# Attention products of two key tiles in one run every second step, with the side work moved in between

### Which function is being tuned?

```python
# x: (8, 32, 32, 384); 12 heads of 32 channels, 20 group vectors per head
n = layernorm(x)
q, k, v = split(n @ W_qkv)                       # per head 1024 x 32
attn = softmax(q @ k.T * 32 ** -0.5)             # 1024 x 1024 per head
gw = softmax(q @ gp.T / softplus(t))             # 1024 x 20 per head
attn = attn * (gw @ gw.T)
attn = attn / (attn.sum(axis=query) + 1e-8)      # normalised over the queries, per key
x = x + (attn @ v) @ W_proj
t = layernorm(x)
x = x + gelu(t @ kron(c_fc_1, c_fc_2).T) @ kron(c_proj_1, c_proj_2).T
```

### Which lines change?

In every second step (odd s) the products with the values of two key tiles follow each other, and in the even steps there are none. In most even steps the side work stands between the group weights and the transposed scores, instead of at the end. SIDE is laid out anew so that nearly all the side work falls on even steps, and the dates of the group weight softmax move with it.

```diff
--- before.py
+++ after.py
@@ -34,6 +34,9 @@
 
 AV_LAG = 3
 
+
+AV_RUN = 2
+
 RING, COPIES, VALUES, G_SLOTS = 6, 3, 4, 2
 
 AV_PARTS = P // HEAD_DIM
@@ -68,24 +71,34 @@
     return tuple(first + i * steps // pieces for i in range(pieces))
 
 
+def every_other(first, steps, pieces=6):
+
+    return tuple(first + 2 * (i * steps // pieces) for i in range(pieces))
+
+
+def is_early(s):
+
+    return LAG < s < DRAIN + LAG and s % AV_RUN == 0 and (s - 1) % TT != 1
+
+
 
 
 SIDE = [
-    ("v", 0, 0, over(0, 3)), ("g", 0, 0, (3,)), ("g", 0, 1, (4,)), ("v", 0, 1, over(5, 3)),
-    ("lse", 0, 0, (8,)), ("q", 1, 0, over(8, 4)), ("q", 1, 1, over(12, 4)), ("logit", 1, 0, (16,)), ("lse", 1, 0, (17,)),
-    ("logit", 1, 1, (18,)), ("k", 1, 0, over(19, 3)), ("k", 1, 1, over(22, 3)), ("lse", 2, 0, (25,)),
-    ("v", 1, 0, over(26, 4)), ("g", 1, 0, (30,)), ("g", 1, 1, (32,)), ("lse", 3, 0, (33,)),
-    ("v", 1, 1, over(34, 4)), ("q", 2, 0, over(38, 3)), ("lse", 4, 0, (41,)),
-    ("q", 2, 1, over(42, 4)), ("k", 2, 0, over(46, 3)), ("lse", 5, 0, (49,)),
-    ("k", 2, 1, over(50, 4)), ("logit", 2, 0, (54,)), ("logit", 2, 1, (56,)), ("lse", 6, 0, (57,)),
-    ("v", 2, 0, over(58, 6)), ("g", 2, 0, (64,)), ("lse", 7, 0, (65,)), ("g", 2, 1, (66,)),
-    ("v", 2, 1, over(67, 6)), ("lse", 8, 0, (73,)),
-    ("proj", 0, 0, (74, 75)), ("proj", 0, 1, (76, 77)), ("proj", 0, 2, (78, 79)), ("lse", 9, 0, (81,)),
-    ("proj", 0, 3, (82, 83)), ("proj", 1, 4, over(84, 2, 4)), ("proj", 1, 5, over(86, 3, 4)), ("lse", 10, 0, (89,)),
-    ("proj", 1, 6, over(90, 3, 4)), ("proj", 1, 7, over(93, 3, 4)), ("lse", 11, 0, (97,)),
+    ("v", 0, 0, over(0, 3)), ("g", 0, 0, (3,)), ("g", 0, 1, (4,)), ("q", 1, 0, over(5, 3)),
+    ("lse", 0, 0, (8,)), ("q", 1, 1, over(8, 4)), ("logit", 1, 0, (12,)), ("v", 0, 1, over(13, 3)), ("logit", 1, 1, (16,)),
+    ("lse", 1, 0, (17,)), ("k", 1, 0, every_other(18, 2)), ("k", 1, 1, every_other(22, 2)), ("lse", 2, 0, (25,)),
+    ("v", 1, 0, every_other(26, 3)), ("g", 1, 0, (32,)), ("lse", 3, 0, (33,)), ("g", 1, 1, (34,)),
+    ("v", 1, 1, every_other(36, 3)), ("lse", 4, 0, (41,)), ("q", 2, 0, every_other(42, 2)),
+    ("q", 2, 1, every_other(46, 2)), ("lse", 5, 0, (49,)), ("k", 2, 0, every_other(50, 2)),
+    ("k", 2, 1, every_other(54, 2)), ("lse", 6, 0, (57,)), ("logit", 2, 0, (58,)), ("logit", 2, 1, (60,)),
+    ("v", 2, 0, every_other(62, 2)), ("lse", 7, 0, (65,)), ("g", 2, 0, (66,)), ("g", 2, 1, (68,)),
+    ("v", 2, 1, every_other(70, 2)), ("lse", 8, 0, (73,)),
+    ("proj", 0, 0, (74, 74)), ("proj", 0, 1, (76, 76)), ("proj", 0, 2, (78, 78)), ("proj", 0, 3, (80, 80)), ("lse", 9, 0, (81,)),
+    ("proj", 1, 4, (82, 82, 84, 84)), ("proj", 1, 5, (86, 86, 88, 88)), ("lse", 10, 0, (89,)),
+    ("proj", 1, 6, (90, 90, 92, 92)), ("proj", 1, 7, (94, 94, 96, 96)), ("lse", 11, 0, (97,)),
 ]
 
-GW_EXP, GW_SUM, GW_NORM = (0, 20, 58), (1, 21, 59), (2, 22, 60)
+GW_EXP, GW_SUM, GW_NORM = (0, 18, 62), (1, 19, 63), (2, 20, 64)
 
 FILL_TURNS = 6
 
@@ -885,20 +898,27 @@
                                    attn[:, j % RING, c * AV_W:(c + 1) * AV_W], start=(m == 0), stop=(m == TT - 1))
                 mm.then_inc(av_mm, 1)
 
+            def side_work(s):
+                for turn, (what, g, part, at) in enumerate(SIDE):
+                    for piece, its_step in enumerate(at):
+                        if its_step == s:
+                            side(turn, what, g, part, piece, len(at))
+
             for s in range(STEPS):
                 j = s - LAG
                 if 0 <= j < TILES:
                     group_weights(j)
-                if 0 <= j - AV_LAG < TILES:
-                    weigh_values(j - AV_LAG)
+                if 0 <= j - AV_LAG < TILES and (j - AV_LAG) % AV_RUN == AV_RUN - 1:
+                    for i in range(AV_RUN):
+                        weigh_values(j - AV_LAG - AV_RUN + 1 + i)
+                if is_early(s):
+                    side_work(s)
                 if 0 <= j + 1 < TILES:
                     transposed(j + 1)
                 for tile in s_at(s):
                     scores(tile)
-                for turn, (what, g, part, at) in enumerate(SIDE):
-                    for piece, its_step in enumerate(at):
-                        if its_step == s:
-                            side(turn, what, g, part, piece, len(at))
+                if not is_early(s):
+                    side_work(s)
 
             def project(t):
```

### What did one profiled run look like?

The page is one execution under the profiler, slowest core; times in us unless marked ns, Lnnn a source line. Parts: engine busy times, 40 slices in busy tenths (PEclk is TensorE's granted clock), DMA queues, the critical chain, the costliest instruction groups (busy, mean ns, idle before and its releaser), DMA issues.

```text
span 355.4 us, 6062 instructions; the slowest of 8 cores (343.1 to 355.4 us)
## 1 busy us (share of the span) xinstructions
PE 332.2 (93%) x1996; PEld 202.4 (57%) x1996; DVE 282.2 (79%) x512; ACT 256.7 (72%) x401; POOL 154.1 (43%) x322
## 2 busy tenths in 40 slices
PE   0799989999999999999999999999999999899993
PEld 0666866566665666666555656555665544335451
DVE  2846698999889988889999899999999777476343
ACT  1243599888889888887887988899888856434482
POOL 3660502445444622337454354354434454264263
PEclk9999699999999999999999999999999999995597
DMA  6937743041046340700526135070301200000013
GB/s 168 309 114 177 179 90 90 2 98 44 11 92 148 88 100 11 177 16 12 128 59 156 37 70 115 13 179 17 89 18 28 67 13 17 0 0 3 0 44 135
DMA packets 14383, 27.63 MB, mean 78 GB/s; under 512 B 3920, under 2 KB 9104, under 8 KB 14352
## 3 DMA queue, kind: packets, MB, share of 16 engines
q1 hardware_dynamic: 13408, 26.73, 31.0%
q10 hardware_dynamic: 944, 0.52, 0.6%
HBM read 5.25 MB, written 1.57 MB: 19 GB/s over the span
## 4 chain that ended last, share of the span: by engine, by line
PE 81%; DVE 7%; ACT 5%; issue 3%; DMA 3%; POOL 0%; SPq 0%; DVEq 0%; POOLq 0%; ACTq 0%
PE ps L852 16%; PE ps L884 14%; PE ps L871 12%; PE ps L833 11%; PE ps L775 5%; PE ps L783 4%; PE ps L708 3%; ACT neg_s L627 3%; DMA y<-x 3%; PE ps L942 3%; DVE attn L1115 2%; PE ps L954 2%; DVE neg_s L1104 2%; PE ps L807 2%; PE ps L921 2%
## 5 line engine op out<-in xcount | busy, mean ns | idle before, releaser
L627 ACT ACTIVATE neg_s<-neg_s,neg_max 128x1024 f32<-128x1024 f32 x96 | 110.5, 1152 | 36.6 <-DVE neg_s L1104 36.0
L1104 DVE TENSOR_SCALAR_CACHE_REDUCE neg_s<-ps 128x1024 f32<-128x1024 f32 x96 | 116.7, 1219 | 17.9 <-PE ps L833 16.2
L1115 DVE CUSTOM_DVE_ANT_0 attn<-ps,attn 128x1024 f32<-128x1024 f32 x96 | 117.0, 1218 | 10.6 <-ACT attn L611 7.5
L611 ACT ACTIVATE attn<-ps 128x1024 f32<-128x1024 f32 x96 | 97.1, 1011 | 8.2 <-PE ps L852 7.7
L471 POOL TENSOR_TENSOR crec<-csum,minus_one 128x1 f32<-128x1 f32 x96 | 52.6, 548 | 98.4 <-DVE csum L1115 98.2
L871 PE MATMUL ps<-gb_st,ga_st 96*128 96x512 f32 x192 | 70.8, 450 | 1.7 <-DVE csum L1115 1.5
L852 PE MATMUL ps<-q_st,k_st 98*128 98x512 f32 x192 | 70.6, 449 | 0.7 <-ACT attn L611 0.6
L884 PE MATMUL ps<-attn,vc 128*32 128x256 f32 x768 | 61.1, 391 | 1.3 <-POOL vc L480 1.3
L833 PE MATMUL ps<-k_st,q_st 96*128 96x512 f32 x186 | 60.8, 408 | 0.2
L852 PEld LDWEIGHTS ps<-q_st,k_st 98*128 98x128 f32 x192 | 28.7, 188 | 40.0 <-issue 25.9
L833 PEld LDWEIGHTS ps<-k_st,q_st 96*128 96x128 f32 x186 | 34.8, 192 | 8.8 <-DVE neg_s L1104 1.3
(11 more groups left out here) (108 smaller groups left out, 341.6 us busy)
## 6 DMA issues: line engine op xcount, KB each, us to landing
q_st<-q_hi SPq DMA_DIRECT2D x24, 128.0 KB, 2.3
k_st<-k_hi SPq DMA_DIRECT2D x24, 128.0 KB, 2.4
ga_st<-g_hi SPq DMA_DIRECT2D x24, 128.0 KB, 2.3
gb_st<-g_hi SPq DMA_DIRECT2D x24, 128.0 KB, 2.4
y<-x SPq DMA_DIRECT2D x4, 384.0 KB, 8.4
q_st<-q_lo SPq DMA_DIRECT2D x12, 128.0 KB, 2.4
k_st<-k_lo SPq DMA_DIRECT2D x12, 128.0 KB, 2.4
ga_st<-g_lo SPq DMA_DIRECT2D x12, 128.0 KB, 2.3
```

Source lines behind the costliest of these rows:

```text
L611: act.activation(attn[:, j % RING, :], wide(st_bank(j)), ACT.Exp).then_inc(st_exp, 1)
L627: act.activation(neg_s[:, s % COPIES, :], neg_s[:, s % COPIES, :], ACT.Exp, bias=neg_max[:, s:s + 1], scale=-1.0, accum_out=row_sum[:, s:s ...
L1104: dve.tensor_scalar(neg_s[:, s % COPIES, :], wide(s_bank(s)), -1.0, 3.4e38, ALU.mult, ALU.min, accum_out=neg_max[:, s:s + 1]).then_inc(s_m ...
L1115: dve.tensor_tensor_reduce(a, wide(gg_bank(j)), a, 1.0, 1e-8, ALU.mult, ALU.add, csum[:, j:j + 1]).then_inc(a_ok, 1)
```

### How fast was the old version?

| | |
|---|---|
| time, median of 3 (lowest to highest) | 357.5 us (357.06 to 357.61) |
| span of the profiled execution, slowest core | 355.4 us |
| spans of the eight cores | 343.1 to 355.4 us |
| TensorE matmuls, busy | 332.2 us (93%) |
| VectorE / ScalarE / GpSimd, busy | 282.2 (79%) / 256.7 (72%) / 154.1 us (43%) |
| share of TensorE in the chain that ended last | 81% |
| product with the values, L884 | 61.1 us in 96 tiles |
| VectorE, scores out of PSUM, L1104 | 1219 ns each, 96 times |
| VectorE, probabilities by group weights, L1115 | 1218 ns each, 96 times |
| ScalarE, exponentials, L627 and L611 | 1152 and 1011 ns each, 96 times each |

### What was predicted before the run?

TensorE was taken to bound the attention loop (busy 218.2 of 220 us). Of 14 us saved, 8 us with scores plus 2 us in the last 14 steps come back, less about 0.5 us: 348 us, range 342 to 355.

### Did it help?

Change in run time: +1.9%.

The changed kernel took 363.53 us (median of 4, 361.96 to 365.98) against 357.41 us: a ratio of 1.0187, 95% interval 1.0136 to 1.0238. It is slower by 6.1 us; the prediction said 348 us. Times in this document are medians of all executions of a kernel; the ratios leave out the few in which cores of one die ran at a lower clock and took longer.

A forecast was written before the change was run, and what follows sets the result against it.

The forecast's parts named there:

- the size of a saved visit: Values' column groups: entering and leaving cost 0.3 us beyond the products; 48 of 96 visits go, 14 us of TensorE.
- leaving: Transposed scores after the values: held TensorE 0.57 us against 0.46 for the scores, so 0.11 us per visit.
- how much of it comes back: Stretch with scores: about two thirds of 12 us kept, 8 us, as VectorE has only 18 us free.
- The path to a slower kernel: Even steps with two side work pieces exceed 3.2 us, pairs lengthen by 0.1 us, 361 us; chance of slower 0.11.
- The last 14 steps: End of the attention loop: all 2 us of saving kept, since VectorE is busy only 13.5 of 19 us there.

The follow-up runs named there:

- run 26: Not a label but a count: the kernel before, unchanged, executed 26 more times; 25 took 356.1 to 358.4 us, one took 351.64 us.

### Why was the prediction wrong?

- **The cause.** The kernel became 6.1 us slower because two tiles' products with the values now stand in one run between the group weights and the scores of an odd step, and that place lies on a closed chain: group weights, run, transposed scores, scores, VectorE's pass over the scores, VectorE's product, next odd group weights. With one tile in it, pairs of steps with little side work took 5.0 us; with two, 5.33 us, in the change and with the runs alone, on the old table and with the side work at the end. With those runs alone the loop (VectorE's passes over the scores from tile 14 to 94) took 3.9 us more, with the new table alone 2.2, with the whole change 5.1. With the side work at the end of the step, moving only the run behind the scores took the time from 363.8 to 350.8 us and the loop from 229.0 to 209.6 us. In the changed kernel itself moving the run alone left the loop at 223.5 us, since the side work ahead of the scores then lies on a second chain of the same length: the gain needs both out of the way.
- **Where the 6.1 us lie.** In the profiles (355.4 and 360.5 us, 5.1 apart) the loop gained 5.1 us: 1.0 in its first eight steps, 5.2 in its last 32, which have little side work, and 1.1 came back in the 40 between, which are full of it. In the last 32 the group weights waited 5.8 us for VectorE's product, and 0.8 before. Of the 5.2 us, 1.3 fall into the pair from scores 62, to which the new table's dates move 1.1 us of VectorE's sums out of the 40 steps. Outside the loop 0.9 us more in the last 14 steps and 1.0 us less behind them cancel; where the last 1.0 us between the medians lies is not shown.
- **What held: the size of a saved visit.** The prediction took 0.3 us for entering and leaving the column groups of the values, 14 us in all. In one pair after the change the run of two takes 1.00 us (two single ones 2 x 0.57), the group weights without a run behind them 0.46 (with one 0.63) and the transposed scores without a run ahead 0.54 (with one 0.57): 0.14 + 0.17 + 0.03 = 0.34 us. The sum was right; of its parts, leaving was put at 0.11 us and shows as 0.03 here. With run and side work both behind the scores the 40 steps full of side work took 105.1 us, against 111.9 before and 110.5 with the new table alone: 0.34 and 0.27 us less in each of 20 pairs. The loop took 8.9 us less than before there, near the 8 us that were credited to it. The Trainium skill, "TensorEngine Tiling (Array Packing)", section "Key Properties", says that changing the tiling mode drains TensorE; the trace fits it in that group weights hold it 0.17 us longer when column groups follow, but no run shows the drain by itself.
- **What failed: how much of it comes back in this order.** Of the 14 us, 12 fall into the loop; the prediction granted two thirds of them, on the ground that VectorE had 18 us free there. Free time of an engine was the wrong measure: it does not tell how long a closed chain is. Before, TensorE ran almost without a gap (busy 194.1 of the 195.6 us from scores 22 to 94), in pairs full of side work (up to 6.1 us) and in those with little (5.0 us). But in these the closed chain, added up from the starts in the trace, was already 4.93 us long, so in this order there was next to nothing to win, and the run put 0.43 us more into it (1.00 for 0.57). TensorE's busy time fell from 332.2 to 325.4 us, and its idle time ahead of the group weights rose from 1.7 to 10.0 us.
- **The path to a slower kernel** was named with nearly the right time (361 us), but blamed on heavy even steps with side work ahead of the scores, so the nearness is chance. With the run ahead of the scores, that place of the side work won 5.4 us of the loop: 223.6 us with it and 229.0 with the side work at the end.
- **The last 14 steps**, which have no scores (the last stand in step 94, and not in step 98 as the text on the kernel before has it), were to give 2 us and took 0.9 us more (from VectorE's pass over scores 94 to its product 95). There the chain runs through ScalarE. Timeline of the changed kernel:

```profile
298.53 0.73 PE L865 MATMUL ps<-q_st,k_st 98*128 98x512 f32 x2
...
299.31 1.96 ACT L624 ACTIVATE attn<-ps 128x1024 f32<-128x1024 f32 x2 [1.61 <-PE ps L865]
...
300.38 0.73 PE L884 MATMUL ps<-gb_st,ga_st 96*128 96x512 f32 x2 [0.18 <-ACT attn L624]
...
301.05 1.07 PE L897 MATMUL ps<-attn,vc 128*32 128x256 f32 x16
...
302.05 0.73 PE L865 MATMUL ps<-q_st,k_st 98*128 98x512 f32 x2
```

  From transposed scores over one exponential, group weights and the run to the next transposed scores it is 3.52 us for two tiles, where it was 3.43 us before (289.24 to 292.67), with TensorE's groups following each other without a gap.
- **The table's part.** With the new table alone the kernel took 361.3 us against 357.4, and 2.2 us more in the loop, so the new table, with side work crowded into even steps, later values and other softmax dates, has a cost of its own. The parts do not add up, since each order uncovers another wait: with the runs alone, on the old table, the loop took 3.9 us more than before, with runs and table, side work at the end, 10.5 us more, and with the side work moved ahead of the scores as well, 5.1 us more. How the table's cost divides between these, and why pairs with little side work stay at 5.0 us even with run and side work behind the scores, stays open.

### What carries over to other kernels?

In a pipeline with single buffers, write out the closed chain from a buffer's matmuls over the engine that empties it back to the next matmuls, and see which work lies between: work that saves an engine time but is put into the chain makes the steps longer where the chain is about as long as the engine's work. In this kernel optional work did best where TensorE waits for a buffer to be emptied, in every step at the same place: with run and side work both behind the scores the loop took 209.6 us, with either of them moved ahead 223.5 or 229.0 us. Before crediting saved time, look in the trace which steps the engine binds and which the chain.

### What was unexpected in the hardware?

The end of the kernel, from the last attention tile on, takes 43.5 us on some cores and 49.6 to 50.8 us on others of the same execution, although its code is the same. The kernel before on such a slow core (stretch, length, busy us by engine; the third number from the end is the granted clock):

```profile
308.00:320.00 12.00, 12.00 (x33) 4.91 (x32) 7.87 (x19) 4.16 (x7) 5.58 (x10) 1.00 0.00 0
320.00:338.00 18.00, 17.35 (x68) 8.55 (x66) 8.74 (x23) 8.49 (x18) 6.49 (x13) 0.53 0.00 1
```

and on a core without it:

```profile
302.00:314.00 12.00, 12.00 (x39) 4.95 (x39) 7.07 (x18) 3.89 (x6) 5.08 (x9) 1.00 0.00 0
314.00:326.00 12.00, 11.35 (x75) 5.98 (x74) 9.46 (x25) 8.63 (x20) 7.08 (x13) 1.00 0.01 2
```

On the first, TensorE had been busy 12.00 of 12 us at the higher level (2.4 GHz), and then was granted 0.53 of it on average, near the lower level (1.2 GHz), for 18 us; on the second it had been just as busy, 12.00 of 12 us, and kept 1.00 over the same work. What decides between the two stays open. Three of eight cores had the long end in the profile before and three after (a fourth 46.6 us), none with the runs alone. It goes with the kernel, though, and is not spread by chance over all of them: in each of the four executions of the change three to five cores have a mean clock of 0.957 to 0.969; in all four with the side work at the end and all ten with the runs alone no core is below 0.982.

The device time is that of the slowest core, so this moves it by up to 7 us beside what an edit does to the loop. The kernel before was run 26 more times beside the experiments: in 25 of them one to four cores were at 0.968 or lower, and these took 356.1 to 358.4 us; in the one where no core was below 0.983 it took 351.64 us.
